# Attention: the rotary embedding read straight from the projection bank by VectorE

## Time and profile before

| | us |
|---|---|
| time, median of 3 runs (lowest to highest) | 2436.32 (2433.55 to 2442.42) |
| the profiled execution | 2431.15 |
| its span | 2429.4 |
| TensorE busy in the span | 2176.5 (90%) |
| VectorE busy | 1724.6 (71%) |
| GpSimd busy | 1169.5 (48%) |
| ScalarE busy | 1156.1 (48%) |
| busy in the attention, 330 to 1190 us (860 us): TensorE | 818.7 |
| VectorE | 619.6 |
| GpSimd | 522.3 |
| ScalarE | 486.0 |

### The profile page before, as it was taken

How to read it: one execution, slowest core, us unless ns; L and a number is a source line. 1 busy time by engine, 2 the same in 40 slices (tenths; PEclk the granted TensorE clock), 3 DMA queues, 4 the chain that set the end, 5 groups by cost and what they waited for, 6 DMA issues and landing times. The chain is left out here.

```text
span 2429.4 us, 35682 instructions
## 1 busy us (share of the span) xinstructions
PE 2176.5 (90%) x11932; PEld 1652.7 (68%) x11932; DVE 1724.6 (71%) x3391; ACT 1156.1 (48%) x2266; POOL 1169.5 (48%) x1035
## 2 busy tenths in 40 slices
PE   7999789999999999999969998998887989877898
PEld 5777668888888888888857786686333334323587
DVE  6454367777676777777665543877888999899776
ACT  4333255565555556555543332422574656644431
POOL 2122355666565656666322222341377776767242
PEclk9999989999999999999989999999898989989899
DMA  3000100000000000000020000001000000000101
GB/s 109 1 1 1 53 10 1 4 12 10 1 9 8 10 1 1 1 1 1 1 74 1 1 1 16 27 14 30 1 1 0 1 0 1 1 0 0 35 21 35
DMA packets 26169, 30.04 MB, mean 12 GB/s; under 512 B 5745, under 2 KB 23409, under 8 KB 25986
## 3 DMA queue, kind: packets, MB, share of 16 engines
q1 hardware_dynamic: 25986, 27.73, 3.6%
HBM read 25.63 MB, written 2.10 MB: 11 GB/s over the span
## 5 line engine op out<-in xcount | busy, mean ns | idle before, releaser
L2121 POOL TENSOR_TENSOR mamba_state_times_C<-mamba_state,mamba_C_on_all 128x512 f32<-128x512 f32 x256 | 340.7, 1352 | 162.3 <-DVE mamba_state L2585 114.9
L1554 POOL TENSOR_SCALAR attn_prob<-attn_prob,attn_inv_row_sum,attn_step_gate 128x256 f32<-128x256 f32 (+7 forms) x256 | 211.7, 828 | 252.7 <-DVE attn_inv_row_sum L1869 250.6
L103 POOL TENSOR_TENSOR gffn_hiddenT_lo<-gffn_gate_up,gffn_hiddenT_hi 128x512 fp32r<-128x512 f32 x88 | 114.4, 1300 | 402.5 <-ACT gffn_hiddenT_hi L790 402.0
L1780 ACT CAST attn_probT_hi<-banks 128x512 fp32r<-128x512 f32 (+3 forms) x384 | 172.3, 484 | 234.8 <-PE banks L1668 234.8
L2194 PE MATMUL banks<-mamba_state_times_C,all_ident 128*128 128x512 f32 x512 | 273.8, 636 | 7.0 <-POOL mamba_state_times_C L2121 5.6
L103 DVE TENSOR_TENSOR attn_probT_lo<-banks,attn_probT_hi 128x512 fp32r<-128x512 f32 (+3 forms) x384 | 200.1, 549 | 59.3 <-ACT attn_probT_hi L1780 58.2
L1862 DVE TENSOR_REDUCE attn_row_max<-banks 128x1 f32<-128x256 f32 (+7 forms) x256 | 192.1, 751 | 65.4 <-PE banks L1659 62.5
L1772 ACT ACTIVATE attn_prob<-banks,attn_minus_max 128x256 f32<-128x256 f32 (+7 forms) x256 | 192.6, 752 | 38.9 <-DVE attn_minus_max L1864 38.7
L2413 ACT ACTIVATE banks<-mamba_delta,mamba_A 128x512 f32<-128x512 f32 x244 | 168.2, 691 | 66.6 <-DVE mamba_state L2585 64.9
L107 PE MATMUL banks<-attn_probT_hi,attn_v_hi 128*128 128x256 f32 (+1 forms) x640 | 184.8, 289 | 15.5 <-DVE attn_probT_lo L103 15.5
L1668 PE MATMUL banks<-all_ident,attn_prob 128*128 128x128 f32 x1152 | 173.3, 278 | 17.6 <-DVE attn_probT_lo L103 17.6
(11 more groups left out here) (405 smaller groups left out, 6556.4 us busy)
## 6 DMA issues: line engine op xcount, KB each, us to landing
rffn_w<-in_f_w SPq DMA_DIRECT2D x16, 256.0 KB, 2.8
gffn_raw_w<-in_f_gate_proj_w SPq DMA_DIRECT2D x2, 1408.0 KB, 6.7
gffn_raw_w<-in_f_up_proj_w SPq DMA_DIRECT2D x2, 1408.0 KB, 9.6
gffn_raw_w<-in_f_down_proj_w SPq DMA_DIRECT2D x2, 1408.0 KB, 7.1
all_x<-in_x SPq DMA_DIRECT2D x4, 512.0 KB, 11.4
attn_wq<-in_at_wq SPq DMA_DIRECT2D x4, 512.0 KB, 4.0
attn_wo<-in_at_wo SPq DMA_DIRECT2D x4, 512.0 KB, 3.9
rffn_w<-in_f_w SPq DMA_DIRECT2D x16, 128.0 KB, 2.7
```

Of the source, the lines that this page charges most:

```text
L103: return eng.tensor_tensor(lo, value, hi.bitcast(F32), ALU.subtract)
L1554: pl.tensor_scalar(pr, pr, rden[:, n:n + 1], step_gate[:, b, i, h:h + 1], ALU.mult, ALU.mult).then_inc(s_sp, 1)
L1780: act.copy(pT.hi[:, lo:lo + width, i % TB * P:(i % TB + 1) * P], turn[part % 2][:, 0:width * P].rearrange("p (j q) -> p j q", j=width)).th ...
L2121: pl.tensor_tensor(hc[:, g % HCR, :], h[:, g % HR, :], call[:, g // C % 2, :], ALU.mult).then_inc(s_hc, 1)
```

```diff
--- before.py
+++ after.py
@@ -1383,7 +1383,7 @@
         k0, k1 = Split(pool, "k_first", [P, NB, BLK]), Split(pool, "k_second", [P, BLK])
         v = Split(pool, "v", [P, QT, DH])
         q = Split(pool, "q", [P, 2, BLK])
-        straight, swapped = pool.sb("rope_straight", [P, BLK]), pool.sb("rope_swapped", [P, BLK])
+        swapped = pool.sb("rope_swapped", [P, BLK])
         roped = pool.sb("roped", [P, BLK])
         top = pool.sb("row_max", [P, SLOTS])
         ntop = pool.sb("minus_max", [P, SLOTS])
@@ -1404,7 +1404,6 @@
         weights = {"wq": (raw_q, wq), "wk": (raw_k, wk), "wv": (raw_v, wv), "wo": (raw_o, wo)}
 
         s_pj = pool.sem("projected")
-        s_rs = pool.sem("rope_straight")
         s_rw = pool.sem("rope_swapped")
         s_rc = pool.sem("rope_cos")
         s_rd = pool.sem("roped")
@@ -1527,14 +1526,7 @@
                 take_rest(pl, wgate.lo[:, :, :], raw_gate[:, :, :], wgate.hi[:, :, :]).then_inc(logits.s_w, 1)
                 for n in ("wk", "wq", "wv", "wo"):
                     pool_cut_weight(pl, n, 0)
-                prime(pl, (s_rc, NR - len(START)), (s_rd, NR - len(START)), (s_rl, NR - len(START)), (s_sp, SLOTS))
-
-                def rope_cos(m, what, which):
-                    c = which if what == "k" else which // HG
-                    cols = slice(c * BLK, (c + 1) * BLK)
-                    pl.wait_ge(s_rs, m)
-                    pl.wait_ge(s_rl, m - 1)
-                    pl.tensor_tensor(roped[:, :], straight[:, :], cos[:, cols], ALU.mult).then_inc(s_rc, 1)
+                prime(pl, (s_rd, NR - len(START)), (s_rl, NR - len(START)), (s_sp, SLOTS))
 
                 def rope_add(m):
                     pl.wait_ge(s_rc, m)
@@ -1554,9 +1546,7 @@
                     pl.tensor_scalar(pr, pr, rden[:, n:n + 1], step_gate[:, b, i, h:h + 1],
                                      ALU.mult, ALU.mult).then_inc(s_sp, 1)
 
-                pl.wait_ge(s_tab, 32)
                 for i, (what, which) in enumerate(START):
-                    rope_cos(start_count(i), what, which)
                     rope_add(start_count(i))
                     cut(start_count(i), 0, what, which)
 
@@ -1585,9 +1575,6 @@
                         e = slot_events(s - 1, first, last)
                         if e and e[0] in "qk":
                             rope_add(rope_count(g + e[2], e[0], e[1]))
-                        e = slot_events(s, first, last)
-                        if e and e[0] in "qk":
-                            rope_cos(rope_count(g + e[2], e[0], e[1]), e[0], e[1])
 
                 steps(pl, step, lambda g, b, hk: scale(g, b, SLOTS - 1))
 
@@ -1611,7 +1598,8 @@
                     elif what == "o":
                         pe.wait_ge(s_xa, (g + ahead) * 4 + which + 1)
                     else:
-                        pe.wait_ge(s_rs, rope_count(g + ahead, what, which))
+                        pe.wait_ge(s_rw, 2 * rope_count(g + ahead, what, which))
+                        pe.wait_ge(s_rc, rope_count(g + ahead, what, which))
 
                 def project(b, what, which, wsem, hk, dst=bank):
 
@@ -1687,7 +1675,8 @@
                     if i < len(START):
                         what, which = START[i]
                         if i:
-                            pe.wait_ge(s_rs, start_count(i - 1))
+                            pe.wait_ge(s_rw, 2 * start_count(i - 1))
+                            pe.wait_ge(s_rc, start_count(i - 1))
                         project(0, what, which, "wk" if what == "k" else "wq", 0, start_bank)
 
                 norm.pe(pe, logits, start_project)
@@ -1739,13 +1728,7 @@
                 act.copy(wgate.hi[:, :, :], raw_gate[:, :, :]).then_inc(s_gh, 1)
                 for n in ("wk", "wq", "wv", "wo"):
                     act_cut_weight(act, n, 0)
-                prime(act, (s_rs, NR - len(START)), (s_rh, NR - len(START)), (s_vh, 2), (s_ex, SLOTS), (s_ph, NP), (s_oh, UNITS))
-
-                def straight_copy(m, src=bank):
-                    act.wait_ge(s_pj, m)
-                    act.wait_ge(s_rc, m - 1)
-                    act.wait_ge(s_rw, 2 * m - 2)
-                    act.copy(straight[:, :], src[:, :]).then_inc(s_rs, 1)
+                prime(act, (s_rh, NR - len(START)), (s_vh, 2), (s_ex, SLOTS), (s_ph, NP), (s_oh, UNITS))
 
                 def cut(g, b, what, which, m):
                     act.wait_ge(s_rd, m)
@@ -1789,8 +1772,6 @@
                 def start_block(i):
                     if 0 < i <= len(START):
                         cut(1, 0, *START[i - 1], start_count(i - 1))
-                    if i < len(START):
-                        straight_copy(start_count(i), start_bank)
 
                 norm.act(act, logits, start_block)
                 start_block(len(START))
@@ -1800,8 +1781,6 @@
                 def step(g, b, hk, first, last):
                     for s in range(SLOTS):
                         e = slot_events(s, first, last)
-                        if e and e[0] in "qk":
-                            straight_copy(rope_count(g + e[2], e[0], e[1]))
                         if s >= LAG:
                             prob_hi(g, s - LAG)
                         elif not first:
@@ -1838,17 +1817,19 @@
 
             @block.vector
             def _(dve):
-                prime(dve, (s_rw, 2 * (NR - len(START))), (s_vl, 2), (s_mx, SLOTS), (s_nb, SLOTS), (s_ri, SLOTS), (s_pl, NP),
+                prime(dve, (s_rw, 2 * (NR - len(START))), (s_rc, NR - len(START)), (s_vl, 2), (s_mx, SLOTS), (s_nb, SLOTS), (s_ri, SLOTS), (s_pl, NP),
                       (s_ol, UNITS), (s_xa, 4))
 
-                def swap(m, what, which):
+                def turn_halves(m, what, which, src=bank):
                     c = which if what == "k" else which // HG
                     cols = slice(c * BLK, (c + 1) * BLK)
                     half = P // 2
-                    dve.wait_ge(s_rs, m)
+                    dve.wait_ge(s_pj, m)
                     dve.wait_ge(s_rd, m - 1)
-                    dve.tensor_tensor(swapped[0:half, :], straight[half:P, :], sin[half:P, cols], ALU.mult).then_inc(s_rw, 1)
-                    dve.tensor_tensor(swapped[half:P, :], straight[0:half, :], sin[0:half, cols], ALU.mult).then_inc(s_rw, 1)
+                    dve.tensor_tensor(swapped[0:half, :], src[half:P, :], sin[half:P, cols], ALU.mult).then_inc(s_rw, 1)
+                    dve.tensor_tensor(swapped[half:P, :], src[0:half, :], sin[0:half, cols], ALU.mult).then_inc(s_rw, 1)
+                    dve.wait_ge(s_rl, m - 1)
+                    dve.tensor_tensor(roped[:, :], src[:, :], cos[:, cols], ALU.mult).then_inc(s_rc, 1)
 
                 def v_lo(g, c):
                     dve.wait_ge(s_vh, g * 2 + c + 1)
@@ -1891,7 +1872,7 @@
                     i = m - START_LAG
                     if 0 <= i < len(START):
                         dve.wait_ge(s_tab, 32)
-                        swap(start_count(i), *START[i])
+                        turn_halves(start_count(i), *START[i], start_bank)
 
                 norm.dve(dve, start_swap)
                 for m in range(NBLK, len(START) + START_LAG):
@@ -1904,7 +1885,7 @@
                         maxima(g, s)
                         e = slot_events(s - 1, first, last)
                         if e and e[0] in "qk":
-                            swap(rope_count(g + e[2], e[0], e[1]), e[0], e[1])
+                            turn_halves(rope_count(g + e[2], e[0], e[1]), e[0], e[1])
                         e = slot_events(s, first, last)
                         if e and e[0] == "o":
                             residual(g + e[2], seq(b, e[2]), e[1])
```

## The result

| | before | after |
|---|---|---|
| time, median (lowest to highest) of 6 runs each | 2435.39 (2432.05 to 2442.42) | 2626.03 (2616.20 to 2640.46) |
| ratio, 95% interval | 1 | 1.0783 (1.0762 to 1.0805) |
| span of the profiled execution | 2429.4 | 2638.7 |

The changed kernel is 7.8% slower, 190 us.

What follows compares the result with a forecast made beforehand. The prediction took TensorE, in its fixed instruction order, to bound the attention stage. Stalls of 94 us, less 25 us of present waits and 7 us of overlap, gave net +62 us: 2498 us, range 2458 to 2530.

Steps and rivals of the forecast that it cites:

- TensorE bounds the stage: Attention stage: TensorE, in fixed instruction order, is busy 818.7 of 860 us and waits only 30 us for VectorE's low parts.
- The work that ScalarE and GpSimd lose is worth nothing: Attention: ScalarE's copy, 0.59 us, and GpSimd's cosine product, about 1.3 us, both removed 80 times; neither engine binds.
- The output job of slot 30: Output product in slot 30, on the bank of slot 29's projection: a stall of 3.6 us, seven times, 25 us.
- A pass costs 0.69 us, from PSUM too: VectorE's three rotation passes: each about 0.69 us, taken from one pass reading a bank in the residual row.
- Jobs two slots behind a projection: Each of eight steps: five first-half projections at 1.4 us, 56 us; four second-half projections at 0.4 us, 13 us.
- Some 25 of the 30 us: Attention: VectorE catches up while TensorE stalls, so 25 of 30 us of present waits for its low parts go.
- overlap saves 7 more: Attention: some of TensorE's stalls for the bank overlap others, which takes 7 us off the sum.

## Why the prediction had the direction and missed the size

A step of the attention has 32 slots, each with the scores of one tile; ten projections in a step are rotated. The main cause: the changed kernel takes 190 us more (2626.03 against 2435.39) because the one PSUM bank that projections, v and the output share is now freed by the engine that gets to it last. ScalarE's copy freed it at once; VectorE frees it in the next slot, behind the row maximum and after three passes of 0.69 us. TensorE, which bounds the stage, waited 148 us for that, 75 times, and its clock fell with the waits, which made its own work 83 us longer. With a wait for VectorE's two sine passes alone put into the kernel before, one line and no other work, the time was 2574.71 us; with the copy and the early release kept and all three passes on VectorE it was 2441.61 us.

The prediction was 2498 us, 62 more than before, in a range of 2458 to 2530. Its steps:

- **TensorE bounds the stage, in a fixed order, so whatever holds it adds to the end: right.** It was busy 95% of the attention before, and its 124 us of added idle time and 83 us of added busy time are the 207 us by which the stage grew.
- **The work that ScalarE and GpSimd lose is worth nothing: right as far as shown.** They shed about 40 and 105 us of busy time and the stage grew by no less than waits and clock account for. With GpSimd's product alone moved to VectorE, and the early release kept, the stage took 879 us against 872. ScalarE's copy was not taken away without the release.
- **The output job of slot 30, one slot behind a projection, waits 3.6 us, seven times: right.** It waited 3.58 us each time, for the row maximum, its scaling and three passes.
- **A pass costs 0.69 us, from PSUM too: right.** All 240 passes took 0.683 to 0.694 us. Before, from the copy in SBUF, the sine passes took 0.684 us at best but up to 1.68 us beside GpSimd: all 39 that took over 0.72 us ran beside one of its instructions on tiles in SBUF, and 17 passes that did so after the change took no longer than the others. The Trainium skill, SBUF — State Buffer, "Who interferes with whom", says that a VectorE instruction with two SBUF inputs contends with a GpSimd instruction that reads SBUF, and one with at most one SBUF input, outside the two-port modes, does not; the traces agree (one input in PSUM after the change, and a spread of 0.002 us or less for each pass).
- **Jobs two slots behind a projection wait 1.4 us in five places of the first half of a step and 0.4 us in four of the second, 94 us in all with slot 30: the first step that failed, by size.** In an ordinary step they were 1.40, 1.92, 1.83, 2.94 and 2.09 us in the early ones (mean 2.0; the last of these jobs is at slot 17) and 1.94, 1.25, 1.24 and 1.65 us in the late ones (mean 1.5), and 148 us in all. The one row that was read, 1.9 us at slot 7, was an ordinary one (1.92 us after); 1.4 and 0.4 stood on no row. The trace of the kernel before had all the others: the start of the sine passes, plus 3 x 0.69, less the start of the next job on the bank. At slots 13 and 23 of the step that was read:

```profile
800.57 0.31 PE L107 MATMUL banks<-attn_wv_hi,attn_xT_hi 128*128 128x128 f32 x1
...
801.47 1.28 DVE L1850 TENSOR_TENSOR attn_rope_swapped<-attn_rope_straight,attn_sin 64x512 f32<-64x512 f32 x1
```
```profile
836.10 0.69 DVE L1850 TENSOR_TENSOR attn_rope_swapped<-attn_rope_straight,attn_sin 64x512 f32<-64x512 f32 x1
...
836.89 0.36 PE L107 MATMUL banks<-attn_wo_hi,attn_headsT_hi 128*128 128x256 f32 x1
```

That gives 2.97 us at slot 13 (2.94 after), where VectorE had the low part of the heads' output to make ahead of the row maximum, and 1.28 us at slot 23 (1.25 after), in the half where 0.4 was taken. Done at all 75 places of that trace it gives 151 us, against 148 measured.
- **Some 25 of the 30 us that TensorE waited for VectorE's low parts (each operand is cut into a high and a low part) come back, and overlap saves 7 more: right but for the 7.** They fell from 30 to 6 us. Of the saving by overlap nothing is seen: TensorE's idle time grew by 124 us, all of 148 - 24.
- **The step that was left out: the clock.** The sum counted each stall at its own length. The granted clock of the attention fell from 0.99 to 0.91 of 2.4 GHz, and TensorE needed 83 us more of busy time for the same matmuls. Behind the 3.58 us stall of one step it stood at 1.2 GHz for most of 7 us. That the waits bring it about is shown by the one-line kernel: clock 0.94, and 52 us lost, with the same work. The Trainium skill, TensorE: Matmul & The Clock Gate, "Terms", puts the penalty of throttled time at that time multiplied by the share of clock pulses withheld, a half here; the trace agrees, as the attention had 191 us at 1.2 GHz after and 20 before, half of the difference is 86 us, and the added busy time is 83 us.

The three terms, 148 - 24 + 83, make the 207 us of the profiled execution. The forecast of +62 us had the first too small by 54 and nothing for the last. The mechanism of the wait was right, as the 3.6 us show; the clock was not in the sum.

The place in the queue is what costs, not the work: with VectorE's three passes ahead of the row maximum, not behind it, the changed kernel took 2507.00 us, 119 us less, with 63 us of waits.

How the clock's loss shares out over the waits can be read from the clock record of the changed kernel, by the last of these waits that had begun when a stretch at 1.2 GHz began. This is an order in time, not a test. Of the 191 us at 1.2 GHz in the attention 72 belong to the eight waits at slot 13 (2.6 to 2.9 us), 34 to those at slot 3, 27 to the seven of 3.58 us at slot 30, 24 to slot 21, 17 each to slots 7 and 11, and none to slots 17, 23, 27 and 29. With the 3.58 us waits cut to 1.25 us the time fell by 24 us and the waits by 16, so those seven account for a small part of the 83 us.

What stays open: why one wait is followed by a stretch at 1.2 GHz and another is not. Its length alone does not decide it: the waits of 2.09 us at slot 17 were never followed by one, those of 1.83 us at slot 11 five times out of eight.

## What to carry to other kernels

Before moving the read of a PSUM bank from one engine to another, look up when the bank is next written and what stands ahead of the new reader in its own queue: the release time is the end of that queue's last read, not the length of the read. Do this at every place of a step, not at one: here the trace of the kernel before gave the waits to within 3 us of 148. If the reader has to change, put its read first in its slot. When TensorE bounds a stage, price a repeated stall at more than its length: here each microsecond of added idle time brought 0.7 us of clock loss (83 / 124), and in the other kernels with these waits 0.5 to 1.0 us.

## What the runs showed of the hardware that was not expected

- Stalls of 1.2 to 3.6 us, ten in a step of about 135 us, were enough to take the mean granted clock of a stage from 0.99 to 0.91. The longest stalls were not the dearest: seven of 3.58 us were followed by 27 us at 1.2 GHz, eight of 2.6 to 2.9 us at another place by 72 us.
- A VectorE product of two fp32 operands costs the same with one in PSUM (0.692 us for 128 x 512) as with both in SBUF (0.693 us for the cosine pass from the copy, which never ran beside a GpSimd instruction). Beside GpSimd the sine passes from PSUM kept their 0.69 us, and those from the copy took up to 1.68 us.
